# Another place for the second chunk's means, variances and roots in a fused attention and feed-forward kernel

## The edit

On VectorE, chunk 1's means, variances and the adding of epsilon (two halves) move from ahead of the second half of the attention statistics to behind gate product 3 of the first half, just ahead of the second half of the middle normalisation. On GpSimd, the two roots for chunk 1 move from behind the second attention root to behind the second middle root, and so behind the splits of hidden tiles 0 and 1. The arithmetic stays the same.

```diff
@@ GpSimd, first() @@
                 round_piece(3)
                 round_piece(4)
                 root("att", 0, 1)
-                roots("x", 1)
                 first_parts(0)
                 first_parts(1)
                 root("mid", 0, 1)
+                roots("x", 1)
                 pool.wait_ge(normed["mid"], TT)
                 first_parts(2)
                 first_parts(3)
@@ VectorE, first() @@
                 norm_mid_apply(0, 0)
                 sum_low(4)
                 low(half_of(fT_lo, 0), two(main[2]), half_of(fT_hi, 0), fT0_hi_set, 1, fT0_lo_set)
-                for h in range(2):
-                    tile_moments("x", 1, h)
-                    add_eps("x", 1, h)
                 norm_att_stats(0, 1)
                 first_gated_half(0, 0)
                 add_att(0, 1)
...
                 mid_stats(0, 1)
                 first_gated_half(0, 2)
                 first_gated_half(0, 3)
+                for h in range(2):
+                    tile_moments("x", 1, h)
+                    add_eps("x", 1, h)
                 norm_mid_apply(0, 1)
                 for o in range(4, HT - 1):
                     first_gated_half(0, o)
```

## What the kernel has to compute

```python
def _layernorm(x, axis=-1, eps=1e-05):
    m = jnp.mean(x, axis=axis, keepdims=True)
    v = jnp.var(x, axis=axis, keepdims=True)
    return (x - m) / jnp.sqrt(v + eps)
# attention
scores = jnp.einsum('bsd,de,bte->bst', input_data, qk, input_data) / SCALE
attn = jax.nn.softmax(jnp.where(causal, scores, -jnp.inf), axis=-1)
att = jnp.einsum('bst,btd,de->bse', attn, input_data, ov)
# feed-forward net
h = jax.nn.silu(_tlin(x, w1_w, w1_s)) * _tlin(x, w2_w, w2_s)
h = jax.nn.gelu(_tlin(h, h1_w, h1_s), approximate=False)
h = jax.nn.gelu(_tlin(h, h2_w, h2_s), approximate=False)
ffn = _tlin(h, w3_w, w3_s)
# the whole
x = x + _layernorm(attention(_layernorm(x)))
x = x + _layernorm(net(_layernorm(x)))
```

## Where the time went without the edit

| what | value |
|---|---|
| time, median of 3 | 773.66 us (773.47 to 775.24) |
| the profiled execution's own time | 774.38 us |
| its span | 772.2 us |
| PE (TensorE) busy | 761.9 us (99%) |
| DVE (VectorE) busy | 553.3 us (72%) |
| ACT (ScalarE) busy | 382.9 us (50%) |
| POOL (GpSimd) busy | 112.6 us (15%) |
| a gate product of half a tile (`first_gated_half`), DVE | 0.48 us |
| chunk 1's second add of epsilon (`x_var_eps`), DVE | 0.17 us, from 29.12 us |
| gate products 0 to 3 of the first half, DVE, start | 30.50, 32.15, 33.74, 34.13 us |
| second set of weight sums read as a flag | set at 42.97 us |
| `x_rows` read back for chunk 1 | issued at 45.1 us |
| first products of the hidden layers of chunk 0, PE | 46.57 us |

### Its profile

One profiled execution on the slowest core, in us unless ns is written; L12 is line 12 of the kernel. 1 busy time (PEld: TensorE's weight loads), 2 busy tenths in 40 slices (PEclk: granted clock), 3 DMA queues, 4 the chain that ended last, 5 costly groups with the idle time before them and its releaser, 6 DMA issues.

```text
span 772.2 us, 11019 instructions
## 1 busy us (share of the span) xinstructions
PE 761.9 (99%) x3932; PEld 652.5 (84%) x3932; DVE 553.3 (72%) x1363; ACT 382.9 (50%) x618; POOL 112.6 (15%) x134
## 2 busy tenths in 40 slices
PE   8999999999999999999999999999999999999997
PEld 7788888888888888888888888888888888888886
DVE  5886885958768586776868688595885958946114
ACT  5686534655445644456335463364634655345331
POOL 4754011201011010110201102011020110101001
PEclk9999999999999999999999999999999999999999
DMA  8910010110000000010000100001000010000000
GB/s 339 376 56 0 1 55 2 35 48 25 31 28 27 27 27 27 27 54 0 27 27 27 54 0 27 27 27 54 0 27 27 27 55 0 0 0 28 1 1 29
DMA packets 18296, 31.95 MB, mean 41 GB/s; under 512 B 2016, under 2 KB 13920, under 8 KB 16864
## 3 DMA queue, kind: packets, MB, share of 16 engines
q1 hardware_dynamic: 17424, 30.83, 11.3%
q10 hardware_dynamic: 848, 0.80, 0.3%
HBM read 27.41 MB, written 4.22 MB: 41 GB/s over the span
## 4 chain that ended last, share of the span: by engine, by line
PE 95%; DVE 3%; POOL 1%; issue 0%; DMA 0%; POOLq 0%; DVEq 0%
PE main L1187 60%; PE main L1156 13%; PE side L1082 4%; PE side L1081 4%; PE side L1080 4%; PE side L1204 4%; PE main L1204 3%; PE main L1379 1%; PE side L1300 0%; DMA x_tok<-in_x 0%; PE side L1379 0%; PE side L1308 0%; DVE low_sum L800 0%; POOL x_moments L378 0%; DVE n_tok L698 0%
## 5 line engine op out<-in xcount | busy, mean ns | idle before, releaser
L1187 PE MATMUL main<-hid_hi,w 128*128 128x512 f32 x1024 | 398.8, 389 | 0.0
L1187 PE MATMUL main<-hid_lo,w 128*128 128x512 f32 x1024 | 398.8, 389 | 0.0
L1187 PEld LDWEIGHTS main<-hid_lo,w 128*128 128x128 f32 x1024 | 192.3, 188 | 39.2
L1187 PEld LDWEIGHTS main<-hid_hi,w 128*128 128x128 f32 x1024 | 192.3, 188 | 39.1
L498 ACT ACTIVATE hid_new<-main,scales 128x512 f32<-128x512 f32 x128 | 88.2, 689 | 212.9 <-PE main L1187 212.7
L665 DVE TENSOR_TENSOR hid_lo<-hid_new,hid_hi 128x512 fp32r<-128x512 f32 x128 | 94.1, 735 | 118.1 <-ACT hid_hi L498 117.2
L1156 PE MATMUL main<-fT_lo,w 128*128 128x512 f32 x224 | 87.2, 389 | 0.0
L1156 PE MATMUL main<-fT_hi,w 128*128 128x512 f32 x224 | 87.2, 389 | 0.0
L498 ACT ACTIVATE hid_hi<-main,scales 128x512 fp32r<-128x512 f32 x128 | 87.2, 681 | 0.0
L747 DVE STREAM_TRANSPOSE turned<-probs 32x96 f32<-32x96 f32 (+1 forms) x224 | 75.3, 336 | 11.0 <-ACT probs L507 7.9
L471 ACT ACTIVATE gated<-main,scales 128x512 f32<-128x512 f32 x56 | 38.7, 690 | 75.0 <-PE main L1156 75.0
(11 more groups left out here) (162 smaller groups left out, 1102.0 us busy)
## 6 DMA issues: line engine op xcount, KB each, us to landing
w_raw<-in_h SPq DMA_DIRECT2D x8, 1024.0 KB, 20.4
x_feat<-in_xT SPq DMA_DIRECT2D x7, 512.0 KB, 3.5
x_rows<-rows_kept SPq DMA_DIRECT2D x7, 512.0 KB, 3.6
x_tok<-in_x SPq DMA_DIRECT2D x7, 512.0 KB, 3.8
out<-y_tok SPq DMA_DIRECT2D x7, 512.0 KB, 2.9
w_raw<-in_w SPq DMA_DIRECT2D x3, 1024.0 KB, 9.7
n_tok<-in_x SPq DMA_DIRECT2D x6, 512.0 KB, 3.8
resid<-in_x SPq DMA_DIRECT2D x1, 512.0 KB, 11.7
```

Source lines behind the costliest of these rows:

```text
L1187: last = pe.matmul(main[o % 4][:, :], w_tile(f"h{n}", k, o * P, P), x, start=start, stop=stop)
```

## Forecast, written ahead of the run

TensorE, busy 99% of the span, was taken as the bound, with gains only from its gaps in the first 50 us. The normalisation starting 1.0 us earlier gave 773.66 - 1.0 = 772.7 us, range 771.9 to 774.0.

## Timing with the edit

Run time stayed within half a per cent, down by 0.13%.

| what | before | after |
|---|---|---|
| time, median | 773.99 us (773.26 to 775.35, 21 executions) | 772.94 us (772.53 to 773.51, 21 executions) |
| ratio after to before | | 0.9987, 95% interval 0.9982 to 0.9993 |
| the profiled execution's own time | 774.38 us | 773.04 us |
| its span | 772.2 us | 771.2 us |

A forecast was written before the change was run, and what follows sets the result against it.

The forecast's parts named there:

- VectorE's row up to the second middle normalisation: On VectorE before the change: work runs unbroken up to this normalisation, and TensorE's transposes wait for it.
- the wait for the middle root: On VectorE before the change: the second middle normalisation waited for GpSimd's middle root, to 35.64 us.
- the statistics of the attention: On VectorE, second half: they can begin near 28.35 us instead of 29.20, so 0.9 us earlier.
- the add of 1.21 us: VectorE's add of epsilon, 27.69 to 28.90 us, read as held by GpSimd's cast; its twin took 0.17.
- the middle root could start near 33.0: On GpSimd: without the two roots (1.34 us) ahead, the middle root begins near 33.0 us instead of 34.91.
- the cost of the moved work: On VectorE: the moved halves come back ahead of the normalisation and cost it some 0.9 us.
- The 0.3 to 0.4 us a half: VectorE's time for the second half alone of the moved work; the first costs as much when not held.
- TensorE sets the pace from there on: From the transposes, near 35.4 us, TensorE sets the pace, so the 1.0 us gain stays.
- The way to the slower side: Moved roots (0.67 us each) hold VectorE's normalisation, a split the moved add: start 36.3, total 774.3 us; no separate chance given.

## Looking back

### Why the prediction was right

Predicted were 772.7 us (771.9 to 774.0) against 773.66; measured were 772.94 against 773.99, a gain of 1.05 where 1.0 was forecast. The 773.66 was a median of three and lay 0.3 us below that of 21, which is why the forecast time is further off than the forecast gain.

The main cause of the measured outcome: VectorE's row that ends in the second middle normalisation, and GpSimd's root ahead of it, both reach their ends earlier, so that TensorE's transposes start at 35.35 us instead of 36.43. Two parts make it up, and a loss is taken off:

- An add of epsilon of two columns on VectorE had been held by a cast of GpSimd. With only chunk 1's two such adds made of single columns, and every order as before, the hidden layers start 0.88 us earlier and the kernel takes 773.25 us instead of 774.14.
- Two roots for chunk 1 had stood ahead of the middle root on GpSimd. With only these moved, the hidden layers start 0.57 us earlier, and the time is 773.45 us instead of 774.14.
- With both, and the means and variances left where they were, the hidden layers start 1.45 us earlier and the kernel takes 772.56 us. The change reaches 1.08, since the moved means and variances take 0.79 us of VectorE and let the normalisation start 0.69 us later than in that kernel, of which 0.37 reach TensorE.

The steps of the prediction, one by one:

- It called VectorE's row up to the second middle normalisation unbroken. That reading was wrong: the trace before has VectorE idle for 0.38 us behind GpSimd's attention root and for 1.03 us behind its middle root. The sum wasn't hurt, as the prediction itself counted the wait for the middle root further on.
- It said that the statistics of the attention could start near 28.35 instead of 29.20, for the add would no longer meet the cast. Right: 28.32, now with a wait of 0.87 us for TensorE's products.
- It read the add of 1.21 us as held by the cast. Right. The add ended at 28.90 and the cast at 28.87, and of the 16 such adds (`x_var_eps`) in the trace before this is the only long one (169, 170 and 1205 ns are their least, median and greatest). Made of single columns in the same place, under the same cast, it took 0.21 us. In the trace after, a like add (`mid_var_eps`) took 0.28 us and ended at 33.06, when GpSimd's subtraction of 32.30 ended at 33.04. By the Trainium skill, "SBUF — State Buffer", section "Who interferes with whom", a VectorE instruction in a 2-port mode and a GpSimd instruction exclude each other, and the first to issue keeps the shared ports to its end; "VectorE: DVE Perf Modes", section "Mode 2×_2P", asks for an outermost dimension, not counting those of size 1, that is even, or odd and equal in source and destination. The two columns that were held, and the single ones that weren't, agree with both. GpSimd's root doesn't agree with the first: in the trace after, an add of two columns took its usual 0.17 us from 34.49, though the profile has a root running on GpSimd from 34.34 to 35.03. The measurement decides: in this kernel a cast held such an add and a root didn't.
- It said that the middle root could start near 33.0 and the normalisation at 34.6. Right: 33.15 and 34.56.
- It put the cost of the moved work at 0.9 us, once more ahead of the normalisation; it measured 0.79. The 0.3 to 0.4 us a half that it gave for this add up to 0.6 to 0.8 and not to 0.9.
- It said that TensorE sets the pace from there on and that the second chunk's roots aren't needed before 43 us. Right: the hidden layers moved by 1.08 us and the span by 1.0, and SyncE issued the writing of those roots at 42.57 us (43.65 before), 6.7 us after the second of them had ended.
- The way to the slower side was that the moved roots hold the normalisation, which is an instruction of the kind that was held. They didn't: it ran in its usual 0.41 us a tile from 34.56 on, under a root that ran from 34.34 to 35.03. It was the second root that took longer, 0.85 us instead of 0.69, and nobody waited for it. The 774.3 us given for this way lies outside the stated range, which ended at 774.0, so the range was drawn without its own strongest rival.

What it left out is that the parts aren't free to be taken singly. It reckoned with the normalisation waiting for whichever of the two engines is later, but didn't say that VectorE's move without GpSimd's is a loss: with VectorE's part alone the kernel took 778.78 us instead of 774.14, since GpSimd, which works in order, stood 3.77 us before roots whose variances came late.

### What to carry to other kernels

Where work is moved on one engine, move what consumes it on the others too: an engine that runs in order waits in the old place for a result that nobody needs yet. A tiny VectorE instruction that takes far longer than its twins, and ends with a GpSimd instruction, may be held by it; look for that before moving work, and test it by changing the instruction's form alone. It may be cheaper to make it a form that isn't held than to give up a place in which it would run in idle time: here, with the roots moved in both, the one brought the hidden layers 1.45 us forward and the other 1.08.

### What the runs showed of the hardware

A VectorE add of 128x2 between tensors in SBUF waits out a GpSimd cast of 128x2048 (1.21 us instead of 0.17), while two of 128x1 in the same place take 0.21 us together, and copies of one element 0.13. A GpSimd power of 128x2 didn't hold VectorE in that way: a normalisation of 128x256 took 0.41 us a tile beside it as without it, and the same add of 128x2 took 0.17.

With VectorE's part alone, 1.03 of the 3.93 us by which the hidden layers came later were lost while TensorE's clock was low. The engine had been idle for 4.24 us; after it began again at 39.41, products of 128x256 first followed each other every 0.12 us, as in the kernel before, and from 40.4 to 43 us every 0.21. The granted clock there was 0.51, which is the level of 1.2 GHz instead of 2.4, and 1.00 again from 44 us on. The shift of 2.90 us at the transposes grew by 1.03 on the way to the hidden layers. In the other kernels of this study no wait in this stretch is over 0.5 us, and in the kernels before and after the windows from 28 to 60 us read 1.00 throughout. The Trainium skill, "TensorE: Matmul & The Clock Gate", section "What's actually happening", names 1.2 GHz as the clock after idleness. This trace agrees on the level, and shows the fall only 0.9 us after the engine had begun again.
